# A background copy of 50,000 rows, cut into 98 pieces instead of 20

## The chip, the cores and the metric

The kernel runs on one core of a Trainium2 chip. The metric is the device time of one launch in microseconds (us); a comparison of two kernels goes by their runs on the same chip. A core has five engines that run beside each other and wait for each other by semaphores: PE (TensorE, matrix products), DVE (VectorE), ACT (ScalarE), POOL (GpSimd) and SP (SyncE, which only issues transfers here). Sixteen DMA engines move the data. Direct transfers are issued by SP, and gathers and scatters by row index (indirect transfers) by POOL.

## What is computed

Two graph layers on 50,000 nodes of 256 numbers and 12,500 edges sorted by target. Layer 0 is two attention convolutions, layer 1 a message network; each stands behind a normalization and is added to its input.

```
h = jnp.maximum(_layernorm(x, axis=-1), 0.0)
x = x + _L0_gnn_ref(h, src, dst, ...)      # two gat_conv: feat = h @ W, softmax over a node's edges, segment sums
h = jnp.maximum(_layernorm(x, axis=-1), 0.0)
x = x + _L1_gnn_ref(h, edge_index, edge_attr_16, ...)   # messages per edge, segment sum, update per node
return x
```

A node that is no edge's target gets nothing from layer 0 (the sums over its edges are empty, and the second convolution adds only the first's zeros), so for most of the 50,000 nodes the `x` after layer 0 is the `x` that came in.

## The kernel before, in words

The program has four phases, each a block in which the five engines run their own instruction lists. A phase ends in a barrier of all engines (`end_phase`), so nothing of a phase starts before all of the one ahead of it is done. The first phase (names with `a_`) gathers the rows of both ends of each edge, normalizes and multiplies them, ranks the edges and scatters one row per edge, ordered by target, to `by_dst`. The second (`b_`) does both convolutions, the third (`m_`) the messages, the fourth (`u_`) the update of all nodes. The change lies in the first.

The node table `Xfull` holds `x` after layer 0. It begins as a plain copy of `x`, DRAM to DRAM, 51.2 MB, which SP issues in the first phase (line 265); the second phase overwrites the rows of nodes with edges, after a wait for `copied`, and the third and fourth read the table.

The first phase works on 98 tiles (`TILES`) of 128 edges. Ahead of its main loop it makes one-hot tables and counts edges per node, with the first seven tiles' normalization strewn in (`norm_at`). In the main loop, a step T of DVE (`norm_step`) takes the statistics of tile T (lines 340 and 342, which wait for the two gathered operands `a_xs` and `a_row`), and between them work on earlier tiles: ranks of tile T-9, the low part of tile T-7, the source one-hots of tile T-7. ACT normalizes tile T-4 in its step T and counts up `normed` at line 484. PE transposes and multiplies tiles T-5 and T-8.

POOL goes through its list in order. For each tile it first scatters the finished tile t-15 to `by_dst` (line 309) and then gathers tile t's two operands (lines 298 and 301). Before the gather of tile t it waits until `normed` has reached t-7 (the gather's buffer, `XRING` = 8 deep) and until the scatter of tile t-16 has landed (`row_out`, since the row buffer is `RING` = 16 deep):

```
if t >= XRING: pool.wait_ge(normed, t - XRING + 1)
if t >= RING:  pool.wait_ge(row_out[t % RING], 16 * (t // RING))
```

That scatter was issued just one tile earlier in POOL's list. SP has nothing else to do in the main loop than the copy: piece k waits for `normed` to reach 7 + 4k (`LEAD` = 7), so a piece goes out each four tiles; ahead of one piece SP also stores the table `end_of`, when `table_made` says that it is there.

Of the kernel before, what the change touches and what calls it, by code (L numbers as in the profile page):

```python
# [15 lines left out]
N_NODES, D = 50000, 256  # L16
# [6 lines left out]
TILES = -(-N_EDGES // P)  # L23
# [28 lines left out]
RING = 16  # L52
XRING = 8
LEAD = 7
COPIES = 20
assert RING % 2 == 0
STAGED = 512

# [1 line left out]
def build(nc, x, src, dst, attr, W1, al1, ar1, W2, al2, ar2, mW1, mb1, mW2, mb2, uW1, ub1, uW2, ub2, out):  # L60
    ctx = ExitStack()

    def dram(name, shape, dt):
        return nc.dram_tensor(name, shape, dt, kind="Internal").ap()
# [6 lines left out]
    Xfull = dram("Xfull", [N_NODES, D], F32)  # L71
    GS = dram("GS", [EDGES, HIDDEN], F32)

    with ctx:
# [3 lines left out]
        def sem(name):  # L78
            return ctx.enter_context(nc.semaphore(name))
# [15 lines left out]
        def pipelined(eng, stages, n, slots=UN):  # L95

            lags = [lag for _, lag in stages if lag is not None]

            def step(i, c):
                for stage, lag in stages:  # L100
                    if lag is None:
                        stage()
                        continue
                    g = slots * i + c - lag
                    if not isinstance(g, int) or 0 <= g < n:
                        stage(g, (c - lag) % slots, i + (c - lag) // slots)

            first = -(-(max(lags) + slots) // slots)
            for T in range(first * slots):
                step(T // slots, T % slots)  # L110
            with eng.Fori(first, (n - 1) // slots) as i:
                for c in range(slots):
                    step(i, c)
            for T in range((n - 1) // slots * slots, n + max(lags)):
                step(T // slots, T % slots)
# [14 lines left out]
        def staged(n, *stages):  # L130

            for T in range(n + max(lag for _, lag in stages)):
                for stage, lag in stages:
                    if 0 <= T - lag < n:
                        stage(T - lag)
# [28 lines left out]
        copied = sem("x_copied")  # L164

        with ExitStack() as c:
# [66 lines left out]
            with nc.Block() as block:  # L233
                @block.sync
                def _(sp):
                    sp.wait_ge(keyset, 1)
                    for k, keys_of in ((0, dst), (1, src)):
                        body = keys_of[0:FULL_PARTS * TILES].rearrange("(p t) -> p t", t=TILES)
                        sp.dma_start(key[0:SPREAD, k, :], body[0:SPREAD, :]).then_inc(k_in, 16)
                        sp.dma_start(key[SPREAD:FULL_PARTS, k, :], body[SPREAD:FULL_PARTS, :]).then_inc(k_in, 16)  # L240
                        sp.dma_start(key[FULL_PARTS:P, k, 0:REST], keys_of[FULL_PARTS * TILES:N_EDGES].unsqueeze(0)).then_inc(k_in, 16)
                    for i, a in enumerate((al1, ar1, al2, ar2)):
                        sp.dma_start(av[:, i, :], a.rearrange("h d -> (h d)").partition_broadcast(P)).then_inc(w_in, 16)
                    sp.dma_start(w1a[:, :, 0:D], W1.rearrange("(k p) n -> p k n", p=P)).then_inc(w_in, 16)
                    sp.dma_start(w2a[:, :, 0:D], W2.rearrange("(k p) n -> p k n", p=P)).then_inc(w_in, 16)
                    with nc.allow_non_contiguous_dma(reason="bias columns, once"):
                        sp.dma_start(mb2c[:, :], mb2.rearrange("(k p) -> p k", p=P)).then_inc(w_in, 16)
                    sp.dma_start(ub1r[:, :], ub1.partition_broadcast(P)).then_inc(w_in, 16)
                    sp.dma_start(ub2r[:, :], ub2.partition_broadcast(P)).then_inc(w_in, 16)
                    sp.wait_ge(z_set, 2)  # L250
                    sp.dma_start(F2[NO_ROW:NO_ROW + 1, :], zrow[:, :]).then_inc(w_in, 16)
                    sp.dma_start(by_src[0:1, :], sentinel[:, :]).then_inc(z_out, 16)
                    sp.wait_ge(pay_set, 1)
                    body = attr.bitcast(I32)[0:FULL_PARTS * TILES, :].rearrange("(p t) f -> p t f", t=TILES)
                    sp.dma_start(pay[0:SPREAD, :, 2:ROW], body[0:SPREAD, :, :]).then_inc(a_in, 16)
                    sp.dma_start(pay[SPREAD:FULL_PARTS, :, 2:ROW], body[SPREAD:FULL_PARTS, :, :]).then_inc(a_in, 16)
                    sp.dma_start(pay[FULL_PARTS:P, 0:REST, 2:ROW],
                                 attr.bitcast(I32)[FULL_PARTS * TILES:N_EDGES, :].unsqueeze(0)).then_inc(a_in, 16)
                    each = N_NODES // COPIES
                    for k in range(COPIES):  # L260
                        sp.wait_ge(normed, LEAD + 4 * k)
                        if k == 4:
                            sp.wait_ge(table_made, 1)
                            sp.dma_start(end_of.rearrange("(p n) o -> p (n o)", p=P), end_d[:, :]).then_inc(table_up, 16)
                        sp.dma_start(Xfull[k * each:(k + 1) * each, :], x[k * each:(k + 1) * each, :]).then_inc(copied, 16)
                    sp.wait_ge(table_up, 16)
                    sp.wait_ge(z_out, 16)
                    sp.wait_ge(a_in, 48)
                    sp.wait_ge(w_in, W_LOADS)
# [354 lines left out]
        end_phase()  # L624
        WEIGHTS = (("mw1", 2 * KD, HIDDEN), ("mw2", KH, D), ("uw1", 2 * KD, HIDDEN), ("uw2", KH, D))
        W_COLS = 2 * sum(k * n for _, k, n in WEIGHTS)
        NA = -(-W_COLS // FROW)
        low = sb("low", [P, NA, FROW])
# [9 lines left out]
        with ExitStack() as c:  # L638
# [129 lines left out]
            with nc.Block() as block:  # L768
# [48 lines left out]
                def _(pool):  # L817
# [39 lines left out]
                    def write_row(t):  # L857
                        pool.wait_ge(placed, t + 1)
                        pool.sem_inc(apart, 1)
                        pool.indirect_dma_start(out=by_src, out_offset=bass.IndirectOffsetOnAxis(ap=place[:, t:t + 1], axis=0),  # L860
                                                in_=pay[:, t, :], in_offset=None).then_inc(row_out, 16)
# [11 lines left out]
                    for t in range(EARLY):  # L873
                        write_row(t)
                    pool.wait_ge(copied, 16 * COPIES)
                    t = EARLY
# [1099 lines left out]
```

## Time and profile before

| | us |
|---|---|
| median of 3 runs | 3375.14 |
| lowest and highest run | 3368.45, 3392.01 |
| the profiled execution | 3376.35 |
| its span, first to last instruction | 3374.6 |

The profiled execution's time is its span and 1.75 us around it. Durations below come from this execution. Over the whole span the profile gives PE as busy for 2673.2 us (79%), DVE for 2581.3 us (76%), ACT for 1578.4 us (47%) and POOL for 1555.1 us (46%), at a mean granted TensorE clock of 0.899 of full speed; these are means over four phases with different limits, so the phase of the change is read by itself. A time in a row is counted from the span's start.

### The profile page before, as it was taken

Reading aid. Unit: us, or ns where it says so; the run is one execution under the profiler, and the core shown is the slowest. Engines: PE = TensorE matmul, PEld = TensorE weight load, DVE = VectorE, ACT = ScalarE, POOL = GpSimd, SP = SyncE. Lnnn points to the kernel's source line nnn. Section 1 sums busy time; section 2 is a strip of 40 time slices with the busy share of each in tenths; the row PEclk is TensorE's granted clock in tenths of the full one; section 3 lists DMA queues with packets and bytes.
Section 4 is the critical chain, followed back from the end, with each engine's and each line's share of the span. In section 5 each row is a group of like instructions: output and inputs, shape, how many; then the busy total and the mean of one; then the engine's idle time right before and its main releaser. Section 6 shows DMA issues by size and latency. Waiting matters only on the chain. (4 is left out here: it accounts for less than half of the span.)

```text
span 3374.6 us, 58534 instructions
## 1 busy us (share of the span) xinstructions
PE 2673.2 (79%) x18015; PEld 2326.7 (69%) x18015; DVE 2581.3 (76%) x7197; ACT 1578.4 (47%) x3357; POOL 1555.1 (46%) x1490
## 2 busy tenths in 40 slices
PE   6667665355860002999999989999999999999999
PEld 2556554354430002999999979999999999999998
DVE  8555556887997785666666648888888898888887
ACT  1544543354432222444444435555555555555554
POOL 3555554730777735332332214444444444444443
PEclk7877888689985555999999989999999999999999
DMA  3666663464953442222222213333233333323332
GB/s 71 235 212 224 228 211 93 122 185 148 121 61 113 153 146 87 73 80 76 76 87 78 76 66 93 92 93 96 93 91 91 91 93 96 92 91 91 95 94 65
DMA packets 304796, 378.05 MB, mean 112 GB/s; under 512 B 100598, under 2 KB 242138, under 8 KB 303398
## 3 DMA queue, kind: packets, MB, share of 16 engines
q1 hardware_dynamic: 230870, 250.81, 24.1%
q0 software_dynamic: 73808, 125.88, 14.5%
q8 instruction: 47, 0.77, 0.1%
q14 instruction: 71, 0.58, 0.1%
HBM read 314.89 MB, written 194.32 MB: 151 GB/s over the span
## 5 line engine op out<-in xcount | busy, mean ns | idle before, releaser
L1789 POOL DMA_INDIRECT u_gb<-GS,u_idx x391 | 393.4, 1006 | 776.3 <-ACT u_gb L1879 709.6
L1926 PE MATMUL u_U_ps<-low,u_hT_hi 128*128 128x512 f32 x1564 | 428.9, 396 | 0.0
L1947 PE MATMUL u_O_ps<-low,u_uT_hi 128*128 128x256 f32 x3128 | 428.7, 279 | 0.0
L1510 POOL DMA_INDIRECT m_xin<-Xfull,m_idx x196 | 199.8, 1019 | 422.1 <-ACT m_xn L1631 358.8
L1947 PEld LDWEIGHTS u_O_ps<-low,u_uT_hi 128*128 128x128 f32 x3128 | 393.2, 188 | 0.0
L1899 ACT ACTIVATE u_xn<-u_xt,u_nmr,u_rstd 128x256 f32<-128x256 f32 x391 | 214.1, 595 | 333.9 <-DVE u_nmr L1829 331.6
L1926 PEld LDWEIGHTS u_U_ps<-low,u_hT_hi 128*128 128x128 f32 x1564 | 294.5, 188 | 72.0
L1847 DVE SCALAR_TENSOR_TENSOR u_uT_lo<-u_uT_ps,u_uT_hi 128x512 fp32r<-128x512 f32 x391 | 251.9, 686 | 88.5 <-ACT u_uT_hi L1905 84.9
L1905 ACT ACTIVATE u_uT_hi<-u_uT_ps 128x512 fp32r<-128x512 f32 x391 | 212.4, 595 | 153.8 <-PE u_uT_ps L1937 148.4
L1879 ACT ACTIVATE u_gb<-ub1r 128x512 f32<-128x512 f32 x391 | 225.5, 624 | 95.1 <-DVE u_ua L1859 84.8
L1926 PE MATMUL u_U_ps<-low,u_hT_lo 128*128 128x512 f32 x782 | 263.8, 418 | 2.5 <-DVE u_hT_lo L1841 2.5
L1947 PE MATMUL u_O_ps<-low,u_uT_lo 128*128 128x256 f32 x1564 | 262.9, 290 | 2.0 <-DVE u_uT_lo L1847 2.0
L1797 POOL TENSOR_TENSOR u_res<-u_res,ub2r 128x512 f32<-128x512 f32 x196 | 254.2, 1297 | 12.3 <-DVE u_res L1835 7.8
L1859 DVE TENSOR_TENSOR u_ua<-u_U_ps,u_gb 128x512 f32<-128x512 f32 x391 | 251.2, 684 | 8.5 <-PE u_U_ps L1926 4.9
L1435 PE MATMUL b_C<-b_acc,b_carry 128*128 128x256 f32 x2 | 1.2, 715 | 277.5 <-DVE b_acc L1069 277.5
L1682 PE MATMUL m_hid_ps<-m_hT_hi,low 128*128 128x256 f32 x1568 | 219.0, 282 | 0.0
L1947 PEld LDWEIGHTS u_O_ps<-low,u_uT_lo 128*128 128x128 f32 x1564 | 209.4, 189 | 2.7 <-DVE u_uT_lo L1847 2.7
L1937 PE MATMUL u_uT_ps<-ident,u_ua 128*128 128x128 f32 x1564 | 202.7, 273 | 0.9 <-DVE u_ua L1859 0.9
L1682 PEld LDWEIGHTS m_hid_ps<-m_hT_hi,low 128*128 128x128 f32 x1568 | 201.4, 190 | 0.0
L1435 PEld LDWEIGHTS b_C<-b_acc,b_carry 128*128 128x128 f32 x2 | 0.5, 313 | 277.6 <-DVE b_acc L1069 277.6
L1574 DVE SCALAR_TENSOR_TENSOR m_hid_lo<-m_hid_ps,m_hid_hi 128x512 fp32r<-128x512 f32 x98 | 63.1, 686 | 160.7 <-ACT m_hid_hi L1638 160.7
L298 POOL DMA_INDIRECT a_xs<-in_x,a_idx x98 | 96.0, 980 | 189.4 <-issue 140.9
(371 smaller groups left out, 7099.9 us busy)
## 6 DMA issues: line engine op xcount, KB each, us to landing
Xfull<-in_x SPq DMA_DIRECT2D x20, 2500.0 KB, 11.0
u_xt<-Xfull SPq DMA_DIRECT2D x195, 256.0 KB
out_dram<-u_ot SPq DMA_DIRECT2D x195, 256.0 KB, 2.8
GS<-m_gs SPq DMA_DIRECT2D x49, 512.0 KB, 4.4
F<-b_high SPq DMA_DIRECT2D x49, 260.0 KB, 3.6
b_fring<-by_dst SPq DMA_DIRECT2D x49, 256.0 KB, 3.3
H<-b_h SPq DMA_DIRECT2D x49, 256.0 KB, 2.0
b_fring<-H SPq DMA_DIRECT2D x49, 256.0 KB, 2.7
```

The costliest lines, as they stand in the source:

```text
L1510: pool.indirect_dma_start(out=xin[:, s, j, q, :], out_offset=None, in_=Xfull, in_offset=bass.IndirectOffsetOnAxis(ap=idx[:, s, j, q:q + 1] ...
L1682: mm = pe.matmul(o, mw1[w_part][:, q * KD + k, m * P:(m + 1) * P], hT[h_part][:, q, k, :], start=False, stop=((w_part, h_part) == PARTS[-1 ...
L1789: pool.indirect_dma_start(out=gb[:, s, j, :], out_offset=None, in_=GS, in_offset=bass.IndirectOffsetOnAxis(ap=idx[:, s, j:j + 1], axis=0), ...
L1797: pool.tensor_tensor(res[:, s, 0:n, :], res[:, s, 0:n, :], ub2r[:, :].unsqueeze(1).to_broadcast([P, n, D]), ALU.add).then_inc(biased, 1)
L1847: last = dve.scalar_tensor_tensor(uT[1][:, j, :, :].rearrange("p k e -> p (k e)"), uT_ps[j][:, :], 0.0, uT[0][:, j, :, :].rearrange("p k e ...
L1859: last = dve.tensor_tensor(ua[:, j, :], U_ps[j][:, :], gb[:, s, j, :], ALU.add)
L1879: last = act.activation(gb[:, s, j, :], ub1r[:, :], ACT.Copy)
L1899: last = act.activation(xn[:, s % 2, j, :], xt[:, s, j, :], ACT.Identity, scale=rstd[:, j:j + 1], bias=nmr[:, j:j + 1])
L1905: act.activation(uT[0][:, j, :, :].rearrange("p k e -> p (k e)"), uT_ps[j][:, :], ACT.Relu).then_inc(uT_hi_made, 1)
L1926: mm = pe.matmul(U_ps[j][:, :], hT[h_part][:, k, j * P:(j + 1) * P], uw1[w_part][:, k, :], start=((w_part, h_part) == PARTS[0] and k == 0) ...
L1937: mm = pe.transpose(uT_ps[j][:, m * P:(m + 1) * P], ua[:, j, m * P:(m + 1) * P], ident[:, :])
L1947: mm = pe.matmul(O_ps[:, j * D:(j + 1) * D], uT[u_part][:, j, m, :], uw2[w_part][:, m, :], start=((w_part, u_part) == PARTS[0] and m == 0) ...
```

## The change

The number of pieces becomes the number of tiles. Piece k now goes from row k·50000/98 to row (k+1)·50000/98, rounded down, which is 510 or 511 rows, and waits for `normed` to reach k + 2 (at most 98). The store of `end_of` moves from ahead of piece 4 to ahead of piece 12. The later wait for the whole copy counts 98 pieces in place of 20.

```diff
-COPIES = 20
+COPIES = TILES
+COPY_TABLE = 12
...
-                    each = N_NODES // COPIES
+                    starts_at = [k * N_NODES // COPIES for k in range(COPIES + 1)]
                     for k in range(COPIES):
-                        sp.wait_ge(normed, LEAD + 4 * k)
-                        if k == 4:
+                        sp.wait_ge(normed, min(TILES, k + 2))
+                        if k == COPY_TABLE:
                             sp.wait_ge(table_made, 1)
                             sp.dma_start(end_of.rearrange("(p n) o -> p (n o)", p=P), end_d[:, :]).then_inc(table_up, 16)
-                        sp.dma_start(Xfull[k * each:(k + 1) * each, :], x[k * each:(k + 1) * each, :]).then_inc(copied, 16)
+                        sp.dma_start(Xfull[starts_at[k]:starts_at[k + 1], :], x[starts_at[k]:starts_at[k + 1], :]).then_inc(copied, 16)
```

Only SP's list differs between the two programs, and the lines behind the new one count one more. On SP before, from the last load of edge attributes to the first load of the second phase (a row is a transfer's target and source, its shape as descriptors x numbers, and the semaphores that it waits for):

```order
L257 DMA f_pay<-in_edge_attr 1x54x16
L265 DMA Xfull<-in_x 64x10000 [waits a_normed] x4
L264 DMA end_of<-a_end_d 128x391 [waits a_table_made,a_normed]
L265 DMA Xfull<-in_x 64x10000
L265 DMA Xfull<-in_x 64x10000 [waits a_normed] x15
```

And now, from the same place to shortly behind the table's store:

```order
L258 DMA f_pay<-in_edge_attr 1x54x16
L266 DMA Xfull<-in_x 16x8160 [waits a_normed] x4
L266 DMA Xfull<-in_x 16x8176 [waits a_normed]
L266 DMA Xfull<-in_x 16x8160 [waits a_normed] x4
L266 DMA Xfull<-in_x 16x8176 [waits a_normed]
L266 DMA Xfull<-in_x 16x8160 [waits a_normed] x2
L265 DMA end_of<-a_end_d 128x391 [waits a_table_made,a_normed]
L266 DMA Xfull<-in_x 16x8160
```

A piece was 64 descriptors of 10,000 numbers (40,000 bytes), four for each of 16 DMA engines; it is 16 descriptors of 8160 or 8176 numbers (32,640 or 32,704 bytes), one for each. Twelve pieces instead of four stand ahead of the table's store. At the end of the phase SP's list before and now:

```order
L265 DMA Xfull<-in_x 64x10000 [waits a_normed] x15
L233 UNCONDITIONAL_BRANCH [waits a_attr_in,a_weights_in,a_zeros_out,a_table_stored]
L769 UNCONDITIONAL_BRANCH [waits barrier_Pool_Activation_PE_DVE_SP_release]
L772 DMA b_meta<-by_dst 112x98x6
L772 DMA b_meta<-by_dst 16x98x6
```

```order
L266 DMA Xfull<-in_x 16x8160 [waits a_normed] x3
L266 DMA Xfull<-in_x 16x8176 [waits a_normed]
L234 UNCONDITIONAL_BRANCH [waits a_attr_in,a_weights_in,a_zeros_out,a_table_stored]
L770 UNCONDITIONAL_BRANCH [waits barrier_Pool_Activation_PE_DVE_SP_release]
L773 DMA b_meta<-by_dst 112x98x6
L773 DMA b_meta<-by_dst 16x98x6
```

Neither SP nor the barrier at the phase's end waits for the copy's landing; the last pieces are now issued when the last tile has been normalized.

## Rows read from the trace of the kernel before

**Rows 1.** Page, part 4: the chain that ended last, by engine

```profile
PE 40%; ACT 0%; DVE 0%; DMA 0%; issue 0%; DVEq 0%
```

**Rows 2.** Windows: us, busy us (instructions) of each engine, granted clock, DMA share, GB/s

```profile
0.00:83.00 83.00, 53.22 (x175) 20.75 (x176) 72.19 (x303) 15.40 (x34) 30.43 (x40) 0.77 0.38 70
83.00:503.00 420.00, 290.27 (x1845) 231.81 (x1845) 237.83 (x1041) 204.67 (x522) 230.39 (x238) 0.82 0.66 222
```

**Rows 3.** Timeline of SP's queue, first phase: start, us, line, operation, count

```profile
83.85 57.87 SPq L265 DMA_DIRECT2D Xfull<-in_x  x4
161.75 0.36 SPq L264 DMA_DIRECT2D end_of<-a_end_d  x1
162.16 320.58 SPq L265 DMA_DIRECT2D Xfull<-in_x  x16
```

**Rows 4.** Page, part 6, DMA issues: count, KB each, median us to landing

```profile
Xfull<-in_x SPq DMA_DIRECT2D x20, 2500.0 KB, 11.0
```

**Rows 5.** Timeline of DVE, line 340: start, us, operation, [idle before it <- releaser]

```profile
84.13 0.40 DVE L340 BATCH_NORM_STATS2 a_st<-a_xs 128x6 f32<-128x256 f32 x1
...
494.94 0.43 DVE L340 BATCH_NORM_STATS2 a_st<-a_xs 128x6 f32<-128x256 f32 x1 [5.11 <-DMA a_xs<-in_x,a_idx]
...
510.93 0.40 DVE L340 BATCH_NORM_STATS2 a_st<-a_xs 128x6 f32<-128x256 f32 x1
...
525.39 0.40 DVE L340 BATCH_NORM_STATS2 a_st<-a_xs 128x6 f32<-128x256 f32 x1
```

**Rows 6.** Window of line 340 alone: us, busy us (instructions), clock, DMA share, GB/s

```profile
80.00:526.00 446.00, 35.36 (x88) 0.83 0.64 217
```

**Rows 7.** Waits from 80 to 570 us: us in total, times, longest

```profile
POOL a_xs L298 <- issue: 138.4, 75, 7.8
...
DVE a_st L340 <- DMA a_xs<-in_x,a_idx: 53.7, 17, 5.1
DVE a_st L342 <- DMA a_row<-in_x,a_idx: 46.9, 12, 7.3
```

**Rows 8.** Timeline of POOL: start, us, operation, [idle before it <- releaser]

```profile
84.63 0.95 POOL L298 DMA_INDIRECT a_xs<-in_x,a_idx  x1 [1.28 <-ACT a_xn L484]
...
485.07 1.00 POOL L309 DMA_INDIRECT by_dst<-a_row,a_place  x1 [0.30 <-issue]
...
496.64 0.97 POOL L298 DMA_INDIRECT a_xs<-in_x,a_idx  x1 [6.73 <-issue]
...
514.54 1.01 POOL L309 DMA_INDIRECT by_dst<-a_row,a_place  x1 [0.30 <-issue]
515.85 0.97 POOL L298 DMA_INDIRECT a_xs<-in_x,a_idx  x1 [0.31 <-issue]
...
519.68 0.97 POOL L298 DMA_INDIRECT a_xs<-in_x,a_idx  x1 [0.31 <-issue]
```

**Rows 9.** The tile by_dst: scatters issued in 484 to 488, then in 503 to 523

```profile
DMA to landing us min/median/max: 10.8/10.8/10.8
...
DMA to landing us min/median/max: 2.8/2.8/3.1
```

**Rows 10.** Windows of 20 and 10 us, columns as in rows 2

```profile
263.00:283.00 20.00, 16.82 (x86) 13.37 (x84) 11.27 (x50) 9.36 (x24) 10.88 (x12) 0.67 0.66 231
...
513.00:523.00 10.00, 8.98 (x70) 7.56 (x69) 7.87 (x38) 7.01 (x18) 7.61 (x8) 1.00 0.40 131
...
740.00:760.00 20.00, 10.52 (x81) 9.49 (x80) 19.07 (x48) 11.85 (x26) 0.00 (x0) 1.00 0.67 205
```

**Rows 11.** Timeline of PE, line 568, each tile's first product in a step

```profile
251.87 0.23 PE L568 MATMUL ps_a_pick<-ident,a_onehots 128*128 128x128 f16 x1 [0.65 <-DVE f_junk L378]
...
254.81 0.22 PE L568 MATMUL ps_a_pick<-ident,a_onehots 128*128 128x128 f16 x1
...
262.43 0.29 PE L568 MATMUL ps_a_pick<-ident,a_onehots 128*128 128x128 f16 x1 [3.98 <-DVE f_junk L378]
...
267.96 0.31 PE L568 MATMUL ps_a_pick<-ident,a_onehots 128*128 128x128 f16 x1
```

## The prediction

> **What bounds the kernel now.** I read the chain of waits first. It ended last with 40% of the span on PE and nothing to speak of elsewhere [rows 1], and all of that lies in the last phase: the chain is followed back no further than that phase's start. It says nothing of the first phase, which the change touches. The phases are separated by barriers of all engines, so what the first phase gains or loses goes into the total one to one.
>
> So I split the first phase by windows [rows 2]. From 83 to 503 us no engine is full: PE is busy for 290 of 420 us, DVE for 238, POOL for 230. The stretch waits. The SP queue shows that it is the stretch of the copy: 4 pieces from 83.85, the table's store, 16 more up to 482.7 us [rows 3], each of 2500 KB and 11.0 us to landing [rows 4].
>
> Next the pace. DVE takes one tile's statistics per step. From 84.13 to the last, at 525.39, these are 88 instructions [rows 6], 87 steps in 441.3 us, 5.07 per tile. Behind the last piece it goes from 510.93 to 525.39 in four steps, 3.615 per tile [rows 5]. So a tile loses 1.46 us while the copy runs.
>
> Then who waits for what. DVE waits for the landing of its two gathered operands, 53.7 + 46.9 us, and POOL loses 138.4 us ahead of its first gather, 75 times [rows 7]. The profile calls that "issue", since no instruction's end explains it. The code does: the gather waits for the landing of the scatter that was issued one tile before. In the timeline, the scatter of 485.07 should let the gather of about 490.2 go; it goes at 496.64, after 6.73 us idle [rows 8], and that scatter needed 10.8 us to land, where scatters behind the copy need 2.8 [rows 9]. 485.07 + 10.8 is 495.9, and the gather starts 0.77 us later. The bound of this stretch is therefore a burst: each fourth tile a copy piece puts four 40,000-byte descriptors on each DMA engine, a scatter issued beside it lands some 8 us late, POOL stands still, and DVE, ACT and PE run dry behind it.
>
> A second loss follows from the first. The granted clock is 0.82 in the stretch [rows 2], with 20 us at 0.67, and 1.00 right behind the copy [rows 10], so part of the time PE has the lower level, 1.2 GHz instead of 2.4. A PE step takes 2.94 us (251.87 to 254.81) at the upper level and 5.53 us (262.43 to 267.96) at the lower, behind an idle stretch of 3.98 us [rows 11].
>
> **The change part by part.** The bytes copied stay the same. *SP's issues* go from 20 to 98, of about half a us each (16 of them and their waits fit in 320.58 us [rows 3]); SP has nothing else to do until the barrier, so they cost nothing. *The table's store* goes behind 12 smaller pieces instead of 4 large ones and waits for `normed` 14 instead of 23; nobody in this phase waits for it but SP at the end. *The first pieces* go out from `normed` 2 on, ahead of the main loop, where the DMA engines are 0.38 busy [rows 2]; the *last* go out with tile 98, shortly before the phase ends, and nobody waits for them until deep in the second phase. All of these I put at nothing.
>
> *The piece's size* is what counts. First its engine time. Behind the copy the gathers and the scatter of a tile take a DMA share of 0.40 [rows 10] at 3.615 us, 1.45 us. In the stretch the share is 0.66 of 420 us, 277 us [rows 2]; its 83 tiles take 120 of that, so 20 pieces take 157 us and the copy of one tile's share 157/98 = 1.6 us. With 1.45 that is 3.05 us of engine time per tile, under every pace named below, so the DMA engines don't become the bound.
>
> Then the landing of the scatter, L. POOL's list repeats as scatter, gather, gather at 3.83 us (515.85 to 519.68), and a gather starts 1.31 us behind the scatter ahead of it (514.54 to 515.85 [rows 8]). From a scatter to the gather that needs its landing are then 3.83 + 1.31 = 5.14 us, of which 0.77 lie behind the landing. So POOL loses nothing as long as L stays under 4.37. Above that, from a scatter over its landing to the scatter two tiles later are L + 0.77 + 2.52 us (2.52 is 3.83 less 1.31), and the pace is (L + 3.3)/2. For the burst this gives 10.8 + 3.3 - 7.67 = 6.4 us lost, which is the 6.73 less the usual 0.31. With one descriptor per engine, L lies between 2.8 (none ahead) and 2.8 + 1.6 = 4.4 (one ahead on some engine), with which POOL keeps 3.84 to 3.85. If the descriptor of the piece before is still there too, it is 6.0, a pace of 4.65. The nearest row is that of one descriptor, as a piece goes out per tile and takes 1.6 of 3.84 us; I take one ahead at nine tiles of ten and two at the tenth: 0.9 x 3.84 + 0.1 x 4.65 = 3.92 us.
>
> The sum: the gather of tile 14 waits for `normed` 7, as piece 0 does, which goes out at 83.85 [rows 3]; POOL issues it at 84.63 [rows 8], and that of tile 97, the last, 83 tiles later: 84.63 + 83 x 3.92 = 410.0; it lands 4.4 us later, at 414.4. By its own pace DVE would be there at 84.13 + 87 x 3.615 = 398.6, so POOL is late last and bounds. DVE's last step moves from 525.39 to 414.4, **111 us** earlier, and all behind it with it. The gain ends there, as POOL's three instructions per tile are the next bound and DVE's own 3.615 lies close below: with none of the waits left (all at DVE's pace) it would be 126.8 us. The granted clock I expect near 1.00, since PE then idles under 1 us at a time: from 740 to 760 us it is granted 1.00 at 10.5 busy of 20 us [rows 10].
>
> **Against a page of the notes.** The rows show the fixed part of a transfer as time to land, 2.8 us for a scatter [rows 9]. The Trainium skill, "DMA: Bandwidth & Descriptors", section "Rules for kernel authors", advises to coalesce many small transfers into one large one and at least 1 MiB for full bandwidth, against which this change goes. The same page's fit (2.0 us and bytes over 436e3, given for transfers issued by GpSimd) would, as an estimate, make 98 x 3.2 = 314 us of what is 20 x 7.9 = 157 us now. The trace shows no copy piece of this size. The sum above doesn't use the fit.
>
> **The rivals.** *Two descriptors meet more often.* ACT's `normed` comes in pairs, DVE's steps are uneven, and a slow descriptor meets the next. With two ahead at half of the tiles the pace is 4.25, the last landing at 84.63 + 352.8 + 6.0 = 443.4, a gain of 82 us: 3294. With two ahead at all tiles it is 4.65 and 49 us: 3328. For it speaks that the engines are 3.05/3.84 = 79% taken; against it, that the copy comes evenly. *Each piece holds the engines for its fixed part too*, the case on the other side. Place: the 16 DMA engines, in the main loop. A piece then takes 1.6 + 2.8 = 4.4 us, a tile 4.4 + 1.45 = 5.85, which is 0.78 above 5.07: 87 x 0.78 = 68 us slower, 3444. It decides from 5.07 - 1.45 = 3.6 us per piece on. (This is what the advice of the Trainium skill, named above, would come to if its fixed part were engine time.) Against it: behind the copy three transfers of 2.8 us each are made per 3.615 us at a share of 0.40, so that fixed part overlaps. *The clock stays low.* If PE keeps the lower level for half of the tiles, the step is (3.84 + 5.53)/2 = 4.69 us and the gain 87 x 0.38 = 33 us: 3343. Against it stands the clock of 1.00 behind the copy. *The change doesn't do what it says*: 511 rows have few divisors, and a piece on few engines would be slow; but the order shows 16 descriptors for each, so I give it almost nothing.
>
> **How the numbers follow.** The profiled execution has 3376.35 us, its span 1.75 less, and lies 1.2 above the median of the three runs, so the sum needs no correction. Forecast: 3376.35 - 111 = 3265, chance 0.73. Two descriptors at half of the tiles or more, 0.15; the clock, 0.06; the fixed part, 0.04; no effect at all, 0.02. The range must leave out at most 2 in 10: down to 3245, a little under the 3249.5 of DVE's pace as the runs spread by some us, and up to 3310, into the first rival. A change under 1% (34 us) can't be told from none. Faster by more than that are the forecast, the first rival and a third of the clock's cases: 0.90. Within 1%: 0.06. Slower: 0.04.
>
> **What would show it.** In the new profile the pace of DVE's line 340 near 3.9 us; POOL's loss ahead of line 298 down from 138.4 to 0.3 each, some 25 us; scatters landing in 2.8 to 4.4 us; a granted clock above 0.95 and a DMA share near 0.78 in the main loop; the last statistics at 410 to 416 us. I am wrong if scatters land in over 6 us at most tiles, if a piece takes over 3 us to land more than the smallest transfers do, or if the clock stays near 0.8 without POOL's stalls.

## The result and the profile after

The new kernel takes 3295.02 us (median of 4 runs, 3287.61 to 3295.87), the kernel before on the same chip 3376.09. The ratio, of the means of the runs, is 0.9749, 95% interval 0.9711 to 0.9787: 2.5% faster, 81 us by the medians. Forecast were 3265 us and a gain of 111. The profiled execution has 3295.87 us and a span of 3294.1.

The whole gain lies in the first phase. The second begins (its first load on SP) at 486.52 us instead of 569.48, which is 83 us earlier; the last phase's first load of the node table stands at 1923.20 instead of 2003.49, 80 us.

DVE's timeline, the first and the last step that [rows 5] has of before (the new line shifts its number to 341):

```profile
84.17 0.40 DVE L341 BATCH_NORM_STATS2 a_st<-a_xs 128x6 f32<-128x256 f32 x1
...
442.41 0.40 DVE L341 BATCH_NORM_STATS2 a_st<-a_xs 128x6 f32<-128x256 f32 x1
```

The last step moved from 525.39 to 442.41, 83.0 us. From 84.17 on 86 steps take 358.2 us, 4.17 each. Before it was 86 too, at 5.13 each: the window of [rows 6] starts inside the step of 79.98 and counts it, so the prediction's 87 steps and 5.07 are off by one step. The waits from 80 to 500 us, as in [rows 7]:

```profile
POOL a_xs L299 <- issue: 51.7, 79, 1.6
...
DVE a_st L343 <- DMA a_row<-in_x,a_idx: 31.6, 24, 2.6
...
DVE a_st L341 <- DMA a_xs<-in_x,a_idx: 9.2, 8, 2.8
```

POOL's loss ahead of its first gather went from 138.4 to 51.7 us and its longest from 7.8 to 1.6. But 79 usual gaps of 0.3 would be 24 us, so some 28 are left. POOL's timeline shows them spread out, in place of one large stall per burst as in [rows 8]:

```profile
84.67 0.95 POOL L299 DMA_INDIRECT a_xs<-in_x,a_idx  x1 [1.28 <-ACT a_xn L485]
...
228.70 0.97 POOL L299 DMA_INDIRECT a_xs<-in_x,a_idx  x1 [0.94 <-issue]
...
435.01 0.97 POOL L299 DMA_INDIRECT a_xs<-in_x,a_idx  x1 [0.30 <-issue]
```

From 84.67 to 435.01 POOL makes 83 tiles, 4.22 us each, not the 3.83 of its own rhythm. The landing of the scatters issued in 100 to 400 us, which answers to [rows 9], and the window of that stretch (columns as in [rows 2]):

```profile
DMA to landing us min/median/max: 2.8/5.1/5.9
```

```profile
100.00:400.00 300.00, 240.54 (x1644) 192.37 (x1644) 211.66 (x932) 184.33 (x468) 206.90 (x213) 0.93 0.82 251
```

Of the 71 scatters of this stretch the trace gives the landing of 36. None of them takes 10 us any more; but the typical one takes 5.1, over the 4.37 that POOL's list forgives. By the formula of the prediction 5.1 gives (5.1 + 3.3)/2 = 4.20 us per tile, and 4.22 were measured. The granted clock is 0.93 instead of 0.82, and the DMA share 0.82 instead of 0.66 [rows 2].

### The profile page after: what moved, and what is told of

It reads as the page before. It is cut to its first block and busy times, and to the rows that moved or that the text cites. A ratio compares the mean times of both kernels' runs of the same rounds, so it can differ in the third digit from the quotient of the medians.

```text
span 3294.1 us, 58612 instructions
## 1 busy us (share of the span) xinstructions
PE 2652.3 (81%) x18015; PEld 2311.5 (70%) x18015; DVE 2581.3 (78%) x7197; ACT 1579.9 (48%) x3357; POOL 1553.7 (47%) x1490
## 5 line engine op out<-in xcount | busy, mean ns | idle before, releaser
L1938 PEld LDWEIGHTS u_uT_ps<-ident,u_ua 128*128 128x128 f32 x1564 | 175.6, 140 | 1.2 <-DVE u_ua L1860 1.2
```

The source lines that it names most:

```text
L1938: mm = pe.transpose(uT_ps[j][:, m * P:(m + 1) * P], ua[:, j, m * P:(m + 1) * P], ident[:, :])
```

## The experiments

Two questions were open: whether POOL's wait for the scatter's landing really is what the copy costs, before and after; and why the landing came out at 5.1 us and not at 4.4 or less. Where only the main loop is compared, the number is DVE's last statistics step (525.4 before, 442.4 after).

**Same pieces, in bursts.** The 98 pieces go out five at a time.

```diff
-                        sp.wait_ge(normed, min(TILES, k + 2))
+                        sp.wait_ge(normed, min(TILES, LEAD + 5 * (k // 5)))
```

> The 98 pieces of 510 rows stay, but five of them go out at once, each fifth tile: the size of a piece is that of the new kernel, the spacing close to that of the old one. If the even spacing made the gain (each DMA engine then has one copy descriptor at a time ahead of a scatter), scatters land in about 10 us again after each burst, POOL loses some 5 us at each of 19 bursts as it did at 20, and the time goes back to 3350 to 3375 us. If the smaller piece or descriptor by itself made it, the time stays at 3295.

Measured: 3345.21 us, ratio 0.9922 (0.9895 to 0.9948), the last step at 496.3. So about two thirds of the gain (1.7 of 2.5%) are lost with the spacing alone, and the smaller piece by itself doesn't make it. Of the bursts' profile, the waits from 80 to 480 us and the landing of the scatters issued in 80 to 500:

```profile
POOL a_xs L299 <- issue: 106.1, 75, 6.5
```

```profile
DMA to landing us min/median/max: 2.8/4.8/11.6
```

The stalls of over 6 us and landings of over 11 are back. The time is 5 us under the range given: what keeps the last third of the gain is not shown by this run.

**A deeper ring, in both kernels.** With 18 row buffers and the scatter's place unchanged, a gather waits for a scatter issued three tiles earlier.

```diff
-RING = 16
+RING = 18
+LAG = 15
...
-                    staged(TILES, (scatter, RING - 1), (gather, 0))
+                    staged(TILES, (scatter, LAG), (gather, 0))
```

(Three scratch tiles share other buffers, which makes room for the two row buffers.) The new kernel with it:

> The new kernel with 18 row buffers in place of 16, the scatter's place in POOL's list unchanged, so that a gather waits for the landing of a scatter issued three tiles earlier and not one (three scratch tiles share other buffers to make room). If the pace of 4.12 us per tile that is left in the main loop is the landing of the scatter, 5.0 us, by (5.0 + 3.3)/2 = 4.15, the wait is gone up to a landing of 12 us, the pace falls to POOL's 3.84 and the time by 87 x 0.28 = 24 us to about 3271. If the DMA engines, 0.82 taken, or the landing of the gathers set the pace, it stays at 4.12 and the time at 3295.

And the kernel before with it:

> The kernel before, 20 pieces of 2500 rows, with 18 row buffers. If the bursts cost only through POOL's wait for the scatter, 10.8 us to land are under the 12 that the deeper ring forgives, the pace goes from 5.07 to about 3.84 and the time to about 3269, level with the new kernel on the same ring. If the late gathers by themselves stop DVE (it waited 100.6 us for them), most of the loss stays, and the time is above 3340.

Measured: 3255.89 us, ratio 0.9643 (0.9606 to 0.9679), and 3269.30, ratio 0.9679 (0.9641 to 0.9717). The ring alone takes 105 us from the old kernel without touching the copy. The two kernels, 81 us apart on 16 buffers, are 13 apart on 18, with intervals that overlap; in their profiled executions the last statistics step stands at 430.2 in the old one and at 410.1 in the new. The new one came out 15 us under the 3271 expected. That sum took 0.28 us off 87 steps; POOL's gathers in fact go from 4.22 to 3.84 us over 83 tiles, which is 32 us, and the other 7 are open. Waits of the old kernel with the deeper ring, 80 to 480 us, and the landing of its scatters in 100 to 400:

```profile
POOL a_xs L299 <- ACT a_xn L485: 23.1, 15, 2.6
...
POOL a_xs L299 <- issue: 18.2, 57, 0.5
DVE a_st L343 <- DMA a_row<-in_x,a_idx: 14.1, 6, 3.6
DVE a_st L341 <- DMA a_xs<-in_x,a_idx: 11.4, 13, 2.1
```

```profile
DMA to landing us min/median/max: 2.8/6.8/11.1
```

Scatters still land in up to 11.1 us, but the stall ahead of the gather is gone (0.5 at most), and DVE's waits for gathers fell from 100.6 [rows 7] to 25.5 us. So most of the burst's cost was the wait that this program has behind the scatter: of the 115 us between the old kernel's last statistics step (525.4) and the 410.1 of the new one on this ring, 95 go with that wait. The other 20 stay with the bursts. POOL there waits 23.1 us for ACT's normalization, in the new kernel on the same ring 6.4, which points to gathers that land late; no run tests that by itself.

**The copy behind the loop.** All pieces wait for the last tile.

```diff
-                        sp.wait_ge(normed, min(TILES, k + 2))
+                        sp.wait_ge(normed, TILES)
```

> The 98 pieces all go out when the last tile has been normalized, so the main loop of the first phase runs without a copy and the second phase with it. If the copy is all that keeps the main loop from POOL's own pace, that is 3.62 to 3.84 us per tile and the last statistics step stands at 399 to 408 us instead of 442. The second phase then has 190 us of the copy's engine time beside 141 of its own in 272 us, so it gets longer by 60 us or more, and the total is 3315 or worse. If the pace stays near 4.1 without the copy, the copy wasn't what was left.

Measured: 3384.64 us, ratio 1.0033 (1.0014 to 1.0052), the last step at 407.3. Without a copy beside it the loop reaches what POOL's rhythm gives; the new kernel with 18 buffers stands at 410.1, so 3 us are left there. The gain is lost again in the second phase: its first load goes out at 531.0 instead of 486.5, and is issued for 59 us. Its windows over the time of the copy, and over the part in which nothing else runs:

```profile
426.00:592.00 166.00, 12.32 (x81) 9.09 (x79) 14.96 (x48) 4.82 (x14) 6.88 (x11) 0.56 1.00 321
470.00:530.00 60.00, 0.00 (x0) 0.00 (x0) 0.00 (x0) 0.00 (x0) 0.00 (x0) 0.50 1.00 331
```

The DMA engines are full from 426 to 592 us. The pieces go out from 424.7 on, so 98 pieces one behind the other take 167 us at most, 1.7 us each: no fixed part of 2 us or more is added to a piece's engine time. The Trainium skill, "DMA: Bandwidth & Descriptors", section "Anatomy of one DMA — SWDGE (gpsimd) path", has the fit of 2.0 us and bytes over 436e3 for a transfer issued from GpSimd, and puts most of the 2 us down to completion and not to setup. Taken as engine time, as in the prediction's estimate of 314 us for these pieces, which SP issues, it does not describe this trace: they took 167.

**Half pieces.** 196 pieces of 255 rows, two per tile, half a tile apart:

```diff
-COPIES = TILES
-COPY_TABLE = 12
+COPIES = 2 * TILES
+COPY_TABLE = 24
...
-                        sp.wait_ge(normed, min(TILES, k + 2))
+                        if k % 2 == 0:
+                            sp.wait_ge(normed, min(TILES, k // 2 + 2))
+                        elif k // 2 > 2:
+                            sp.wait_ge(tile_read, k // 2 - 2)
```

> 196 pieces of 255 rows, 16,320 bytes per DMA engine, two per tile: one with `normed` as now, one half a tile later with DVE's rank of a tile. If the landing of 5.0 us is the 2.8 us of a free engine and the one copy descriptor that stands ahead, the half descriptor brings it to 3.8 to 4.4, POOL no longer waits, the pace is 3.84 and the time 24 us under the new kernel's, about 3271. If it is the load of the engines (0.82) whatever the descriptors' length, the landing stays at 5 and the time at 3295.

Both halves together, `sp.wait_ge(normed, min(TILES, k // 2 + 2))`:

> The same 196 half pieces, but both of a tile go out with its `normed`, one behind the other. If a scatter, which has several packets on each engine, meets every descriptor that is queued, two half ones cost what the whole one did, and the time stays at 3295. If it meets one descriptor only, the time falls to about 3271 as with the halves apart.

Measured: 3289.04 us, ratio 0.9722 (0.9699 to 0.9744), and 3282.23, ratio 0.9703 (0.9686 to 0.9719). Scatters of 100 to 400 us and the window, of the halves apart:

```profile
DMA to landing us min/median/max: 2.9/4.8/6.8
```

```profile
100.00:400.00 300.00, 241.77 (x1639) 193.07 (x1639) 211.24 (x926) 182.68 (x465) 204.98 (x212) 0.93 0.82 250
```

With half the descriptor the landing hardly moves (4.8 us apart and 4.9 together, in the median). The account that the expectation tested, 2.8 us and one descriptor ahead, falls. The last statistics step stands at 442.7 apart, as in the new kernel (442.4), and at 429.9 together. POOL's pace is 4.25 and 4.11 us per tile, where the formula gives 4.05 and 4.10. Why the halves apart are slower than their landing gives is open; the three ratios' intervals overlap. The 3282 of the halves together lies between the two outcomes that were expected and decides for neither.

**Half the load.** The same short pieces, one per tile, the other half of the copy behind the loop (the wait stays that of the new kernel, so all pieces from 96 on wait for the last tile):

```diff
-COPIES = TILES
-COPY_TABLE = 12
+COPIES = 2 * TILES
+COPY_TABLE = 24
```

> Pieces of 255 rows, one per tile: half of the copy runs in the main loop, with descriptors of 16,320 bytes, and the other half behind it. If the load of the engines sets the scatter's landing (5.0 us at a DMA share of 0.82), it falls at a share near 0.6 to 3.0 to 4.0, POOL waits no more, and the last statistics step stands at 407 to 415 us. If a scatter's landing is its own time and one descriptor whatever the load, it stays near the 4.8 of the halves apart and the step at 430 to 443. The half behind the loop delays the second phase by some 80 us of engine time, so the total is near the kernel before, and only the main loop is read.

And the long ones, each second tile:

```diff
-                        sp.wait_ge(normed, min(TILES, k + 2))
+                        sp.wait_ge(normed, min(TILES, 2 * k + 2))
```

> The same half load in the main loop with the long descriptors: pieces of 510 rows, 32,640 bytes per engine, each second tile; the rest behind the loop. By the load alone the landing is as with the short ones, 3.0 to 4.0 in the median, and the last statistics step at 407 to 415 us. By the descriptor it is 2.8 for one scatter and 5 for the next, POOL loses 0.6 us at each second tile at most, and the step stands at 410 to 430.

Measured: 3322.06 us, ratio 0.9820 (0.9789 to 0.9852), the last step at 416.2; and 3335.01, ratio 0.9865 (0.9834 to 0.9895), at 424.0. Landing and window from 100 to 400 us, of the short ones and then of the long ones:

```profile
DMA to landing us min/median/max: 2.8/3.1/5.0
```

```profile
100.00:400.00 300.00, 246.38 (x1786) 197.44 (x1786) 230.02 (x1009) 199.90 (x505) 224.14 (x231) 0.98 0.67 205
```

```profile
DMA to landing us min/median/max: 2.8/4.0/5.5
```

```profile
100.00:400.00 300.00, 253.15 (x1735) 203.18 (x1734) 220.43 (x977) 191.83 (x490) 216.88 (x224) 0.93 0.63 198
```

At one descriptor length (16,320 bytes) the median landing is 4.8 us with two pieces per tile, at a share of 0.82, and 3.1 with one, at 0.67. At one load (0.63 to 0.67) it is 3.1 for the short descriptors and 4.0 for the long: there the length counts too. The median of the long ones hides two kinds of scatters. Pieces went out at 143.90 and 152.67, and none between them. The scatter issued at 145.33, 1.4 us behind the first, and then the one of 149.16 landed in:

```profile
DMA to landing us min/median/max: 5.5/5.5/5.5
...
DMA to landing us min/median/max: 3.0/3.0/3.0
```

The trace gives the landing of 51 scatters from 100 to 400 us. Those issued from 0.5 us ahead of a piece to 1.5 us behind it, 25, landed in 4.0 to 5.5 us (4.9 in the median); the 10 with no piece issued within 3 us of them in 2.8 to 4.1 (2.8 in the median). So one long piece beside a scatter costs it 1.2 to 2.7 us, at half the load as well, and a scatter with none beside it is mostly not late: in this run it is the piece beside a scatter, and not the mean share, that makes most of its delay. That the two half pieces of a tile count like one whole, because both fall into a scatter's 4.8 us, fits these runs but was not tested by itself. The long ones' last step, 424.0, lies in the range that their expectation gave for the descriptor (410 to 430) and not in that for the load (407 to 415); the short ones missed 407 to 415 by 1 us. At the full load the length hardly shows.

**49 pieces.** 1020 rows each second tile (`COPIES = TILES // 2`, a wait for `normed` 2k + 2, the table ahead of piece 6), one descriptor of 65,280 bytes per engine.

> 49 pieces of 1020 rows, each second tile, one descriptor of 65,280 bytes per engine. If a scatter waits for the descriptor ahead, it lands in about 2.8 + 3.9 = 6.7 us at each second tile, 2.3 over what the ring forgives, and the pace is between 4.4 (a part taken by the lead of the gathers, as with the bursts of five) and 5.0 us: 3320 to 3371. If fewer and larger transfers are better for the engines, it is 3295 or less.

Measured: 3319.41 us, ratio 0.9823 (0.9791 to 0.9855), the last step at 473.2, 0.6 us under the range that the wait gives; from 100 to 400 us the longest landing is 7.0 us and POOL's longest stall 5.6. Fewer and larger pieces are worse here: the ratio is 1, 0.9823 and 0.9749 with 20, 49 and 98 of them.

**The scatter one tile earlier.** The deeper ring's effect in one number, without a buffer more:

```diff
-                    staged(TILES, (scatter, RING - 1), (gather, 0))
+                    staged(TILES, (scatter, RING - 2), (gather, 0))
```

In the new kernel:

> The new kernel with the scatter one tile earlier in POOL's list (tile t-14 in place of t-15, ahead of the gather of tile t), 16 row buffers as before. A gather then waits for the landing of a scatter issued two tiles earlier, which forgives 5.14 - 0.77 + 3.83 = 8.2 us in place of 4.4. If nothing else is waited for, this does what the 18 buffers did: 3256 us, the ratio near 0.964. If the scatter now waits for its place and row (DVE and ACT make them 5 to 6 steps ahead of its turn), POOL loses this instead, and the time stays above 3280.

In the kernel before:

> The kernel before, 20 pieces of 2500 rows, with the scatter one tile earlier in POOL's list. The wait then forgives a landing of 8.2 us; the bursts make scatters land in up to 11, so up to 2.6 us are lost at each of 20 bursts in place of 6.4. If the wait for the landing is the whole cost of a burst, the time lies between the 3269 of the 18 buffers (nothing lost) and 52 us above it, 3321, well under the 3374 of before. If the bursts cost by the late gathers, it stays above 3340.

Measured: 3259.30 us, ratio 0.9653 (0.9614 to 0.9691), the last step at 411.9; and 3317.96, ratio 0.9827 (0.9789 to 0.9865), at 467.7. The new kernel's POOL with it:

```profile
304.42 0.97 POOL L299 DMA_INDIRECT a_xs<-in_x,a_idx  x1 [0.30 <-issue]
...
312.07 0.97 POOL L299 DMA_INDIRECT a_xs<-in_x,a_idx  x1 [0.30 <-issue]
```

These gathers are two tiles apart: POOL goes through at 3.83 us per tile with its usual gap of 0.3, while scatters land in 5.4 us (median) at a share of 0.89. In the old kernel the wait now forgives 8.2 us of up to 11.2, and about half of the 105 us that the deeper ring takes stays lost, near the upper end of the range given. The new kernel with the scatter one tile earlier beats both kernels: 0.9653 against 0.9749, with intervals that do not meet.

**Ring and halves together.**

> The deeper ring and the halves apart together. With the ring POOL no longer waits and goes at its own 3.84 us, so the shorter descriptor has nothing left to give: 3256 as with the ring alone, within 5 us. If the landing of the gathers still costs DVE something there (it waited 14 us for them with the ring alone), up to 10 us less.

Measured: 3264.25 us, ratio 0.9642 (0.9619 to 0.9665), with the ring alone 0.9643. In us it lies 3 over the range given, on a chip on which the kernel before takes 7 us more than on that of the ring alone. Nothing is left for shorter pieces to give.

## Why the prediction was right and where it missed

*What bounds the stretch* was right, and shown: the wait of a gather for the scatter of the tile before. Taking that wait's reach from 4.4 to 8.2 and 12 us, the copy untouched, takes the old kernel to 0.9827 and 0.9679 of its time. Some 20 us of the burst's cost are not in this wait.

*The even spacing as the gain* was right for two thirds of it, which the same pieces in bursts give back; the last third is not explained. The steps put at nothing (98 issues, the table's store, the first and last pieces) cost nothing visible: the next phases are as long as before to 3 us.

*POOL as the next bound* was right, but the new kernel does not reach it: POOL goes at 3.83 to 3.84 us per tile only where the wait is longer (18 buffers, or the scatter one tile earlier). The formula from landing to pace held in the new kernel, where 5.1 us gives 4.20 and 4.22 were measured; for the halves apart it is 0.2 us short.

*The landing* was the step that failed. The prediction took 2.8 to 4.4 us, one descriptor ahead at nine tiles of ten, and a pace of 3.92. It is 5.1 in the median and 4.22. Over 83 tiles these 0.30 us are 25 us, and the last landing, 7.4 us from the last gather to DVE's step in place of 4.4, another 3: the 28 us between a gain of 111 and one of 83. That a piece beside a scatter delays it was right; its price was not. The prediction put one descriptor ahead at its own engine time, 1.6 us at most. With half the load, where only one piece is near, it costs up to 2.7 us, and a piece goes out beside nearly every scatter of the new kernel. Why a descriptor costs a scatter more than its own time stays open.

*The engine time* of a piece was nearly right, that of the gathers and the scatter was too low. The new kernel's DMA queues from 100 to 400 us (packets, MB, share of 16 engines; the first has POOL's gathers and scatters, the second is nearly all copy):

```profile
q0 software_dynamic: 12490, 37.44, 41.2%
q1 hardware_dynamic: 2440, 37.53, 40.8%
```

For 71 tiles and 72 pieces these are 1.74 us per tile, not 1.45, and 1.70 per piece, not 1.6. The 1.45 came from DVE's 3.615 us at a share of 0.40, where POOL's own 3.83 would have given 1.53; and the 1.6 from 83 tiles, where POOL issued the gathers of 79 in that window. The engines are then 82% taken, not 79%.

*The rivals.* The outcome lies at the first rival's 3294, but by luck: it had half of the scatters at 4.4 us and half at 6.0, and the known landings have their median at 5.1 and none above 5.9. The fixed part as engine time did not happen (1.7 us per piece with the DMA engines full). The clock rose to 0.93 in the stretch, short of the 0.95 named and of the 1.00 expected for a PE that idles under 1 us at a time; it still waited up to 2.9 us for DVE.

## What to carry to other kernels

Before a transfer's size is tuned, find the wait that its delay ends in: a wait for a store issued one round earlier turns each late landing into a stall, and more rounds of distance can be worth as much as the best transfer size: here the deeper ring alone took the old kernel to 0.9679 of its time, the smaller pieces alone to 0.9749. Of the copies tried here even pieces, one per round or two half ones, did the least harm. A piece beside another transfer can delay it by more than the piece's own engine time, so measure that delay, apart from the transfers that meet no piece.

## What was not expected of the hardware

At a DMA share of 0.82 the median landing of a scatter rose from 2.8 to about 5 us, and cutting the copy's descriptors from 32,640 to 16,320 bytes, at twice as many pieces, brought it to 4.8 only; with one such piece per tile, at 0.67, it was 3.1. A single long piece, 1.7 us of engine time, made scatters beside it land 1.2 to 2.7 us later. And SP itself can be held by its transfers: with the copy behind the loop the first 12 issues took 7.7 us and the last 86 took 96, each piece landing 52 us after its issue (median), and all engines stood at the phase's barrier for SP, until 531 us.
